# A decoder layer on one core: the last key tile scored ahead of the rest, values spread in one go, and TensorE's cross-attention without a loop

## The chip, the core and the metric

The kernel runs on one core of a Trainium2 chip. Five engines work side by side, each with its own program: TensorE (PE in the profile, its weight loads PEld), VectorE (DVE), ScalarE (ACT), GpSimd (POOL) and SyncE (SP), which here only issues loads. They wait for each other by semaphores. The metric is the time of one execution in microseconds.

## What is computed

A post-norm decoder layer in 32-bit floats: self-attention, cross-attention over a context of 1500 rows, and a feed-forward part of eight experts. The change touches only cross-attention, whose core in the reference is:

```python
def _mha(q, k, v):                     # q: x (32, 56, 256); k and v: ctx (32, 1500, 256)
    qh = q.reshape(B, Sq, HEADS, hd).transpose(0, 2, 1, 3)      # 16 heads of 16
    kh = k.reshape(B, Sk, HEADS, hd).transpose(0, 2, 1, 3)
    vh = v.reshape(B, Sk, HEADS, hd).transpose(0, 2, 1, 3)
    scores = jnp.einsum('bhqd,bhkd->bhqk', qh, kh) / math.sqrt(hd)
    causal = jnp.arange(Sk)[None, :] <= jnp.arange(Sq)[:, None] + (Sk - Sq)
    scores = jnp.where(causal[None, None], scores, MASKED_BIAS)
    attn = jax.nn.softmax(scores, axis=-1)
    return jnp.einsum('bhqk,bhkd->bhqd', attn, vh).transpose(0, 2, 1, 3).reshape(B, Sq, D)

x = _layernorm(x + _mha(x, ctx_2048, ctx_2048))
```

Only the last 55 keys of a row can be masked.

## The kernel before

`self_attention`, `cross_attention` and `feed_forward` run one after the other. `cross_attention` treats 32 batches. A pass of its loop (`body(i)`, i from 0 to 15) treats two of them, par 0 and par 1. Passes 0 and 15 (`NB`) stand apart in the code, passes 1 to 14 are a loop on every engine (`Fori`, L780 for TensorE, L894 for VectorE); SyncE has a loop too.

A batch has `HR` = 12 halves h. A half treats four heads (two units j of two heads) and 500 of the 1500 keys, given by k, rr and g of `half_round(h)`; g goes from 0 to 2 (`NU` = 3) and is the third of the keys. The halves with g = 2 (h = 2, 5, 8 and 11) hold the keys that can be masked; they are called masked halves here. What the engines do in a half:

- **Scores** (`maxima_scores`, L687, two per half): queries against 500 keys, with the queries along the partitions. They serve only to find the row maxima, and belong to a job three halves ahead (`LEAD` = 3). Their result goes into one of three PSUM banks in turn (`RING1`, `bank_free`), and TensorE waits until VectorE has read what was there three units before. The units of a pass are the 48 scores, four turns and the finish; as 53 is no multiple of three, the first two scores of a pass wait for the last two maxima of the pass before.
- **Keys** (`keys`, L716): the same products with the keys along the partitions, four tiles of 125 keys for two units, 8 matmuls. They use the 64 rows of the array that belong to this rr; the scores of the same half use the other 64, except just behind a masked half.
- **Values** (`values`, L746, 16 matmuls): the exponentials of the half before last times the spread values, on all rows.
- **Shift** (`shift`, L732, two per half): adds minus the maximum to the products of keys, on the rows of the keys. Behind it ScalarE takes the exponentials (L908).

In the profile each of these 32-bit matmuls has two instructions, the shift one.

VectorE takes the maxima of the scores (`maximum`, L802; with the tail, L804, in masked halves), replaces the masked products of the last key tile (`mask`, L819 and L823), and reduces the maxima of a head group to the number that is subtracted (`largest`, L813, at h = 3 and h = 9). GpSimd splits this number into two parts (`split`, L601 and L604), TensorE turns them at h = 4 and h = 10 (`turn_max`, L696), and ScalarE places them. In par 0 TensorE also turns the attended values of the pass before (`finish`, L702, at h = 6), and VectorE divides and normalizes them in small steps behind the maxima (`FINAL`; the variance at h = 8, L856), for which GpSimd takes a power (`deviation`, L619).

GpSimd also spreads the values: `widen` (L613 and L615, six pieces) copies a loaded batch into `ctx_ones`, beside columns of ones. It does so in two lots of three pieces. The values of par 1 are spread behind `deviation`, those of the next pass's par 0 as soon as SyncE's load of them (`load_natural`, 1.5 MB, issued at the end of the first batch) has landed. What TensorE waits for in a half stands in these lines:

```python
keys:    pe.wait_ge(s_ex, ...)        # exponentials of the half that held this bank
shift:   if g == NU - 1: pe.wait_ge(s_tm, ...)      # the mask of this half
values:  if h < NU: pe.wait_ge(s_cx, ...)           # spread values, first three halves of a batch
turn:    pe.wait_ge(s_lo, ...)                      # the split
```

## Time and profile before

| | us |
|---|---|
| Median of three executions | 1816.47 (1812.13 to 1821.13) |
| The profiled execution, its own time | 1818.34 |
| Its span in the profile | 1816.5 |
| Self-attention, about | 0 to 230 |
| Cross-attention, about | 230 to 1256 |
| Feed-forward, about | 1256 to 1816 |
| TensorE busy in the span | 1415.5 (78%) |
| VectorE busy | 1113.0 (61%) |
| ScalarE busy | 608.0 (33%) |
| GpSimd busy | 491.1 (27%) |

Busy times are of one profiled execution. The end of a matmul is modelled, so starts are the safer marks. A row of the view in order of time gives the start in us from the start of the span, the time in us, the engine, the line, what is written from what, and in brackets the idle time of the engine just before, with what ended it. "issue" there means that the engine waited for nothing that the profile shows. The granted clock of TensorE is given as a share of full speed, 2.4 GHz; 0.5 is its lower level of 1.2 GHz.

### The profile page before, as it was taken

The numbers are of one execution on the slowest core, as the hardware profiler recorded it, in microseconds if no ns is written. First come the engines' busy times: TensorE is split into PE (matmuls) and PEld (weight loads), VectorE is DVE, ScalarE is ACT, GpSimd is POOL, SyncE is SP. The second block draws the span as 40 slices with busy tenths as digits, with TensorE's granted clock in tenths as the row PEclk, the third lists the DMA queues.
The fourth block names the chain that finished last, engine by engine and source line by source line (L and its number), as shares of the span: only waits on it lengthen the run. The fifth ranks groups of instructions, "written<-read, shape, count | busy, mean of one in ns | idle before, by whom it ended". The sixth has DMA issues, their size and how long they took to land. (4 is left out here: it accounts for less than half of the span.)

```text
span 1816.5 us, 57965 instructions
## 1 busy us (share of the span) xinstructions
PE 1415.5 (78%) x23828; PEld 1013.5 (56%) x23828; DVE 1113.0 (61%) x2487; ACT 608.0 (33%) x949; POOL 491.1 (27%) x922
## 2 busy tenths in 40 slices
PE   5677588887887878788788787887767877877876
PEld 2444366676776667677677666775333534434433
DVE  1777466565565556556556555662487497586585
ACT  1233133333333333333333333333422424224221
POOL 2544222112121121211212112120044254253243
PEclk9777689898998999989899899998878988978987
DMA  7100013332322332333232233223310000000000
GB/s 211 38 0 0 1 49 109 109 99 71 122 87 95 114 93 90 97 110 99 71 122 87 95 114 93 90 79 117 93 35 1 11 0 1 11 0 0 10 1 11
DMA packets 68652, 119.77 MB, mean 66 GB/s; under 512 B 2508, under 2 KB 56908, under 8 KB 68300
## 3 DMA queue, kind: packets, MB, share of 16 engines
q1 hardware_dynamic: 68428, 116.28, 20.1%
q8 instruction: 202, 3.31, 0.8%
q14 instruction: 22, 0.18, 0.0%
HBM read 114.43 MB, written 1.84 MB: 64 GB/s over the span
## 5 line engine op out<-in xcount | busy, mean ns | idle before, releaser
L802 DVE TENSOR_REDUCE mx<-ps 112x1 f32<-112x500 f32 (+1 forms) x768 | 488.9, 653 | 416.0 <-PE ps L687 416.0
L908 ACT ACTIVATE probsT<-ps 125x896 f32<-125x896 f32 x384 | 352.2, 917 | 605.8 <-PE ps L732 602.3
L687 PE MATMUL ps<-ctxT,qbd 32*112 32x500 f32 x1536 | 491.0, 684 | 64.9 <-issue 43.6
L716 PE MATMUL ps<-qbd,ctxT 32*125 32x112 f32 x6144 | 456.1, 290 | 0.5 <-issue 0.5
L716 PEld LDWEIGHTS ps<-qbd,ctxT 32*125 32x125 f32 x6144 | 410.0, 199 | 3.2 <-issue 0.9
L732 PE MATMUL ps<-mT,sel 32*125 32x448 f32 x768 | 187.0, 483 | 77.7 <-DVE ps L823 77.3
L746 PE MATMUL ps<-probsT,ctx_ones 125*32 125x56 f32 x12288 | 242.2, 222 | 0.6 <-ACT probsT L908 0.5
L1231 PE MATMUL ps<-u_stacked,step 128*128 128x448 f32 x384 | 148.3, 476 | 83.0 <-DVE gated L1457 58.5
L746 PEld LDWEIGHTS ps<-probsT,ctx_ones 125*32 125x32 f32 x12288 | 183.0, 114 | 45.7 <-issue 8.0
L1442 DVE TENSOR_TENSOR weighted<-gated,we 128x448 f32<-128x448 f32 x192 | 205.4, 1071 | 0.5 <-PE ps L1214 0.5
L687 PEld LDWEIGHTS ps<-ctxT,qbd 32*112 32x112 f32 x1536 | 148.5, 185 | 98.1 <-issue 52.0
L1321 ACT ACTIVATE silu<-ps 128x448 f32<-128x448 f32 x192 | 103.9, 544 | 295.3 <-PE ps L1231 295.1
L1114 POOL TENSOR_TENSOR acc<-acc,weighted 128x448 f32<-128x448 f32 x144 | 165.6, 1151 | 111.3 <-DVE weighted L1442 111.3
L1231 PEld LDWEIGHTS ps<-u_stacked,step 128*128 128x128 f32 x384 | 71.2, 217 | 166.4 <-ACT silu L1321 92.6
L1457 DVE TENSOR_TENSOR gated<-silu,ps 128x448 f32<-128x448 f32 x192 | 117.6, 612 | 63.1 <-ACT silu L1321 62.0
L732 PEld LDWEIGHTS ps<-mT,sel 32*125 32x125 f32 x768 | 72.8, 186 | 118.5 <-DVE ps L823 96.7
L615 POOL COPY ctx_ones<-ctxN 125x480 f32<-125x480 f32 x192 | 111.9, 583 | 0.0
L1205 PE MATMUL ps<-x2T,w 128*128 128x448 f32 x192 | 103.5, 673 | 5.9 <-ACT silu L1321 5.2
L601 POOL TENSOR_TENSOR nm_split<-nm,unit 112x4 fp32r<-112x4 f32 x64 | 13.2, 206 | 342.5 <-DVE nm L813 342.2
L613 POOL TENSOR_TENSOR ctx_ones<-ctxN,unit 125x32 f32<-125x32 f32 x192 | 45.9, 239 | 159.9 <-DMA ctxN<-in_ctx 149.5
L619 POOL TENSOR_TENSOR rs<-va,mh 128x1 f32<-128x1 f32 x16 | 8.8, 548 | 224.5 <-DVE va L856 224.5
L1205 PEld LDWEIGHTS ps<-x2T,w 128*128 128x128 f32 x192 | 44.6, 239 | 41.8 <-issue 30.6
(143 smaller groups left out, 1340.4 us busy)
## 6 DMA issues: line engine op xcount, KB each, us to landing
ctxT<-in_ctxT SPq DMA_DIRECT2D x64, 750.0 KB, 4.5
ctxN<-in_ctx SPq DMA_DIRECT2D x32, 1500.0 KB
step_raw<-in_b13T SPq DMA_DIRECT2D x4, 768.0 KB, 5.0
acc<-in_b13T SPq DMA_DIRECT2D x4, 768.0 KB, 4.9
xT<-in_xT SPq DMA_DIRECT2D x1, 1792.0 KB, 9.3
X<-in_x SPq DMA_DIRECT2D x2, 896.0 KB
out<-ends SPq DMA_DIRECT2D x32, 56.0 KB
w<-in_w13T SPq DMA_DIRECT2D x1, 1536.0 KB, 8.4
```

What stands on the lines that cost most here:

```text
L615: nc.gpsimd.tensor_copy(cX[:, par, t, 1:H, 0:DH], nat[:, par, t, 1:H, :]).then_inc(s_cx, 1)
L687: nc.tensor.matmul(ps[0:PR, bank, 0:UN], qbd[rows, npar, k, :, :].rearrange("p h n -> p (h n)"), cT[rows, npar, k, u * UN:(u + 1) * UN], s ...
L716: last = nc.tensor.matmul(ps[0:KT, 2 * (h % 2) + j, t * PR:(t + 1) * PR], cT[rows, par, k, at:at + KT], qbd[rows, par, k, :, :].rearrange( ...
L732: nc.tensor.matmul(ps[0:KT, 2 * (h % 2) + j, 0:RG * PR], sel[rows, :], mT[rows, k:k + 1, :].to_broadcast([32, RG, PR]), start=False, stop= ...
L746: last = nc.tensor.matmul(ps[32 * c:32 * c + 32, O, (2 * k + rr) * T:(2 * k + rr + 1) * T], w, pT[:, h % 3, c // 2, t * PR + c % 2 * T:t * ...
L802: nc.vector.reduce_max(mx[:, p, u:u + 1], ps[0:PR, bank, 0:free], AX.X).then_inc(s_mx, 1)
L908: nc.scalar.activation(pT[:, h % 3, :, :], ps[0:KT, bank:bank + 2, 0:RG * PR], ACT.Exp).then_inc(s_ex, 1)
L1114: nc.gpsimd.tensor_tensor(acc[0:w, f, :], acc[0:w, f, :], wt[0:w, n % RING, :], ALU.add).then_inc(s_ac, 1)
L1205: nc.tensor.matmul(ps[:, hb(f) + v, 0:CT], w13[:, v, k, f * P:(f + 1) * P], xT[:, k, :, :, 0:T], start=(k == 0), stop=False, skip_group_ch ...
L1231: last = nc.tensor.matmul(ps[:, hb(f) + v, 0:CT], step13[:, v, e, f * P:(f + 1) * P], um[:, v, e, :], start=False, stop=True, skip_group_c ...
L1442: v.tensor_tensor(wt[:, n % RING, :], pg[:, n % 3, :], we[:, FE[n][1], :], ALU.mult).then_inc(s_wg, 1)
L1457: v.tensor_tensor(pg[:, n % 3, :], si[:, n % 2, :], ps[:, hb(f) + 1, 0:CT], ALU.mult).then_inc(s_pg, 1)
```

## The change

Three edits, all in `cross_attention`.

1. In a masked half TensorE's order is keys of tile 3, values, scores, keys of tiles 0 to 2, shift. The wait for the mask moves from the shift to the keys of tiles 0 to 2. On VectorE the mask stands ahead of the first maximum of the half and not behind it. Other halves keep their order; `attend` only gathers the calls of `values`.
2. Passes 1 to 14 of TensorE are written out one after the other, a Python loop in the place of `Fori`. The other engines keep their loops.
3. GpSimd spreads all six pieces in one lot, each time where the first three stood, and so the second and the fourth `split` of a pass stand behind six pieces and not behind three.

```diff
@@ GpSimd
-                    widen(i, 1, first_half)
+                    widen(i, 1, range(PIECES))
                     split(i, 2)
-                    widen(i, 1, second_half)
...
-                        widen(i + 1, 0, first_half)
+                        widen(i + 1, 0, range(PIECES))
                         split(i, 4)
-                        widen(i + 1, 0, second_half)
@@ TensorE
-                def keys(i, par, h):
+                def keys(i, par, h, tiles):
                     k, rr, g = half_round(h)
-                    if not (isinstance(i, int) and i == 0 and par == 0 and h < 2):
+                    last_first = g == NU - 1
+                    if last_first and 0 in tiles:
+                        pe.wait_ge(s_tm, i * 8 + par * 4 + h // NU + 1)
+                    elif not (isinstance(i, int) and i == 0 and par == 0 and h < 2):
                         pe.wait_ge(s_ex, i * 2 * HR + par * HR + h - 1)
-                    for t in range(4):
+                    for t in tiles:
...
-                                qbd[...], start=(t == 0), stop=False,
+                                qbd[...], start=(t == (3 if last_first else 0)), stop=False,
...
                 def shift(i, par, h):
-                    if g == NU - 1:
-                        pe.wait_ge(s_tm, i * 8 + par * 4 + h // NU + 1)
...
+                def attend(i, par, h, first):
+                    if h >= 2:
+                        values(i, par, h - 2)
+                    elif not (first and par == 0):
+                        values(i - 1 + par, 1 - par, HR + h - 2)
...
+                            if h % NU == NU - 1:
+                                keys(i, par, h, (3,))
+                                attend(i, par, h, first)
                             if not (last_body and par == 1 and h >= LEAD):
                                 for j in range(PG):
                                     maxima_scores(i, par, h, j, first)
-                            keys(i, par, h)
-                            if h >= 2:
-                                values(i, par, h - 2)
-                            elif not (first and par == 0):
-                                values(i - 1 + par, 1 - par, HR + h - 2)
+                            if h % NU == NU - 1:
+                                keys(i, par, h, (0, 1, 2))
+                            else:
+                                keys(i, par, h, (0, 1, 2, 3))
+                                attend(i, par, h, first)
                             shift(i, par, h)
...
-                with pe.Fori(1, NB) as i:
+                for i in range(1, NB):
                     body(i, False, False)
@@ VectorE
                             for j in range(PG):
+                                if j == 0 and h % NU == NU - 1:
+                                    mask(i, par, h)
                                 if scored:
                                     maximum(i, par, h, j)
                                 if j == 0:
-                                    if h % NU == NU - 1:
-                                        mask(i, par, h)
```

TensorE's program in a masked half inside the loop, before. Here `qbd,ctxT` are the keys (L716), `ctxT,qbd` the scores (L687), `probsT,ctx_ones` the values, `mT,sel` the shift; a register instruction or ISA reckons the value that a wait needs, and L729 is the wait for the mask.

```order
L687 MATMUL ps<-ctxT,qbd 112x500
L673 REGISTER_ALU
L687 MATMUL ps<-ctxT,qbd 112x500
L711 REGISTER_ALU
L716 MATMUL ps<-qbd,ctxT 125x112 x8
L740 ISA
L746 MATMUL ps<-probsT,ctx_ones 32x56 x16
L729 ISA
L732 MATMUL ps<-mT,sel 125x448 x2
```

The same half with the change, from the shift ahead of it to the keys of the next half:

```order
L731 MATMUL ps<-mT,sel 125x448 x2
L717 MATMUL ps<-qbd,ctxT 125x112 x2
L745 MATMUL ps<-probsT,ctx_ones 32x56 x16
L684 MATMUL ps<-ctxT,qbd 112x500 x2
L717 MATMUL ps<-qbd,ctxT 125x112 x6
L731 MATMUL ps<-mT,sel 125x448 x2
L684 MATMUL ps<-ctxT,qbd 112x500 x2
L717 MATMUL ps<-qbd,ctxT 125x112 x8
```

The keys are split 2 and 6, the scores stand behind the values, and the register instructions are gone, as every wait now has a constant.

TensorE's program at the start of the loop before, where every branch leads back to; ahead of it stands the last shift of a pass and behind it the first scores of the next. With the change the shift is followed by the scores, as in the rows above.

```order
L732 MATMUL ps<-mT,sel 125x448 x2
L780 UNCONDITIONAL_BRANCH
L780 ISA
L687 MATMUL ps<-ctxT,qbd 112x500
L673 REGISTER_ALU
L687 MATMUL ps<-ctxT,qbd 112x500
```

The branch and the loop's register go.

GpSimd's program in the loop, from the third piece of the values of par 1 on, before (the power of L619 and two and a half pieces stand ahead of it):

```order
L615 COPY ctx_ones<-ctxN 125x2x15x16
L597 REGISTER_ALU
L601 TENSOR_TENSOR nm_split<-nm,unit 112x4
L604 TENSOR_TENSOR nm_split<-nm,nm_split 112x4
L613 TENSOR_TENSOR ctx_ones<-ctxN,unit 125x2x16
```

and with the change, from the sixth piece on:

```order
L613 TENSOR_TENSOR ctx_ones<-ctxN,unit 125x2x16
L615 COPY ctx_ones<-ctxN 125x2x15x16
L597 REGISTER_ALU
L601 TENSOR_TENSOR nm_split<-nm,unit 112x4
L604 TENSOR_TENSOR nm_split<-nm,nm_split 112x4
L629 ISA
```

The split (L601 and L604) has moved behind the three pieces that followed it.

## Rows read from the trace of the kernel before

**Rows 1.** Waits of TensorE, 150 to 1240 us: total, times, longest

```profile
PE ps L732 <- DVE ps L823: 77.3, 124, 0.7
PE ps L687 <- issue: 43.6, 13, 3.7
PE ps L696 <- POOL nm_split L604: 38.6, 59, 2.0
PE ps L687 <- DVE y L836: 12.2, 15, 0.8
```

**Rows 2.** Branches of two loops, by line: duration ns min/median/max, first and last start

```profile
L780 PEldq COMPARE_BRANCH  x14: 79/3426/3851, 351.1 to 1193.7; - x14
...
L894 DVEq COMPARE_BRANCH  x14: 50/56/63, 350.2 to 1192.9; - x14
```

**Rows 3.** TensorE in order of time: start us, us, instruction, idle before

```profile
700.12 0.47 PE L732 MATMUL ps<-mT,sel 32*125 32x448 f32 x2
...
702.64 0.47 PE L732 MATMUL ps<-mT,sel 32*125 32x448 f32 x2 [0.66 <-DVE ps L823]
702.95 0.67 PE L687 MATMUL ps<-ctxT,qbd 32*112 32x500 f32 x2
...
704.13 0.60 PE L746 MATMUL ps<-probsT,ctx_ones 125*32 125x56 f32 x32
704.66 0.47 PE L732 MATMUL ps<-mT,sel 32*125 32x448 f32 x2
706.82 0.32 PE L696 MATMUL ps<-cst,nm_split 112*128 112x112 f32 x1 [1.69 <-POOL nm_split L604]
```

**Rows 4.** VectorE in order of time, the same masked half

```profile
701.34 0.62 DVE L802 TENSOR_REDUCE mx<-ps 112x1 f32<-112x445 f32 x1
...
702.01 0.08 DVE L804 DVE_READ_ACCUMULATOR2_ANT mx<- 112x1 f32 x1
702.04 0.06 DVE L819 MEMSET seen<- 128x1 f32 x1
...
702.62 0.18 DVE L852 BATCH_NORM_AGGREGATE mv<-st 128x2 f32<-128x6 f32 x1
702.72 0.59 DVE L802 TENSOR_REDUCE mx<-ps 112x1 f32<-112x445 f32 x1
...
703.35 0.15 DVE L856 TENSOR_SCALAR va<-mv 128x1 f32<-128x1 f32 x1
703.98 0.68 DVE L802 TENSOR_REDUCE mx<-ps 112x1 f32<-112x500 f32 x1 [0.48 <-PE ps L687]
```

**Rows 5.** GpSimd in order of time

```profile
703.58 0.55 POOL L619 TENSOR_TENSOR rs<-va,mh 128x1 f32<-128x1 f32 x1 [13.63 <-DVE va L856]
704.10 0.24 POOL L613 TENSOR_TENSOR ctx_ones<-ctxN,unit 125x32 f32<-125x32 f32 x1
...
706.27 0.21 POOL L601 TENSOR_TENSOR nm_split<-nm,unit 112x4 fp32r<-112x4 f32 x1
...
732.22 0.24 POOL L613 TENSOR_TENSOR ctx_ones<-ctxN,unit 125x32 f32<-125x32 f32 x1 [10.39 <-DMA ctxN<-in_ctx]
```

**Rows 6.** TensorE in order of time, second batch and end of the pass

```profile
712.79 0.47 PE L732 MATMUL ps<-mT,sel 32*125 32x448 f32 x2 [0.69 <-DVE ps L823]
...
735.31 0.31 PE L696 MATMUL ps<-cst,nm_split 112*128 112x112 f32 x1 [0.25 <-POOL nm_split L604]
...
737.25 0.47 PE L732 MATMUL ps<-mT,sel 32*125 32x448 f32 x2
...
745.60 0.97 PE L746 MATMUL ps<-probsT,ctx_ones 125*32 125x56 f32 x32
```

**Rows 7.** Busy us (and count) by engine, clock, DMA, three stretches

```profile
678.90:684.00 5.10, 5.08 (x74) 4.64 (x74) 1.31 (x3) 0.92 (x1) 0.00 (x0) 0.53 0.37 127
684.60:706.00 21.40, 17.54 (x443) 14.38 (x439) 14.21 (x44) 8.58 (x11) 2.83 (x9) 1.00 0.24 81
707.00:711.50 4.50, 4.50 (x76) 3.95 (x75) 1.60 (x4) 1.18 (x2) 1.92 (x5) 0.62 0.01 4
```

More of the change, by code:

```diff
@@ L621, in body @@
                 def body(i, first, last):
-                    first_half, second_half = range(PIECES // 2), range(PIECES // 2, PIECES)
                     split(i, 1)
@@ L717, in keys @@
                                 ps[0:KT, 2 * (h % 2) + j, t * PR:(t + 1) * PR], cT[rows, par, k, at:at + KT],
-                                qbd[rows, par, k, :, :].rearrange("p h n -> p (h n)"), start=(t == 0), stop=False,
+                                qbd[rows, par, k, :, :].rearrange("p h n -> p (h n)"), start=(t == (3 if last_first else 0)), stop=False,
                                 skip_group_check=True)
-                            if g == NU - 1 and t == 3:
+                            if last_first and t == 3:
                                 last.then_inc(s_st, 1)
@@ L754, in body @@
                         for h in range(HR):
+                            if par == 0 and h == 0 and first:
+                                pe.wait_ge(s_sel, 2)
                             if h in MU and not (last_body and par == 1 and h == MU[1]):
@@ L761, in body @@
                                     maxima_scores(i, par, h, j, first)
-                            if par == 0 and h == 0:
-                                if first:
-                                    pe.wait_ge(s_sel, 2)
-                            keys(i, par, h)
-                            if h >= 2:
-                                values(i, par, h - 2)
-                            elif not (first and par == 0):
-                                values(i - 1 + par, 1 - par, HR + h - 2)
+                            if h % NU == NU - 1:
[3 more added lines that the diff above has]
+                                attend(i, par, h, first)
                             shift(i, par, h)
```

## The prediction

> **What bounds the kernel now.** I read the waits of TensorE first [rows 1], then the branches [rows 2], then one loop pass in order of time, engine by engine [rows 3 to 6], and last the granted clock of its stretches [rows 7]. In cross-attention TensorE is the engine that everybody waits for. Its own idle time has four named causes [rows 1]: the mask of VectorE ahead of the shift (77.3 us, 124 times), "issue" ahead of the scores (43.6 us, 13 times), the split maxima of GpSimd ahead of the turn (38.6 us, 59 times), and the division (12.2 us, 15 times). The 13 issue waits are the 13 taken branches of TensorE's loop: its branch has a median of 3426 ns over 14 (the shortest, 79 ns, is the one not taken), while VectorE's has 56 ns [rows 2]. Behind long idle time the granted clock also stays low: 0.53 of full speed (nearly all of it the 1.2 GHz level) in the 5.1 us behind a branch and 0.62 in the 4.5 us behind the long wait for GpSimd, but 1.00 in the stretch between them, whose waits are 0.7 us long [rows 7]. So a removed gap counts more than its length: about 5.1 x 0.47 = 2.4 us at most behind a branch, 4.5 x 0.38 = 1.7 us behind GpSimd's wait; I take 2.1 and 1.4, since the first matmuls of a restart have nothing to catch up with.
>
> I time a half (24 per pass of the loop, 12 per batch) from the start of the shift ahead of it, S. In the rows of a masked half [rows 3]: shift 700.12, the stalled shift 702.64, scores 702.95, values 704.13. So from S to the values of the next half it takes 4.01 us. The other plain masked halves of the pass take 3.9 to 4.2 (the rows of the view go on in the same way); I take 4.06.
>
> **Part 1, the last key tile first.** No work is removed from a masked half; its 8 matmuls of keys become 2, then 16 of values, then the scores, then 6. The stall (0.66 us here) goes. Three things come instead. (a) The scores no longer run beside the shift ahead of them. Scores now start at S + 0.31 (the shift holds the rows, 702.64 to 702.95) + 0.30 (one key tile, an estimate from the 0.29 us of a key matmul) + 0.53 (values, 704.13 to 704.66) = S + 1.14; call this X [rows 3]. (b) VectorE finishes the maxima of this half so much later. It starts one 1.03 us after the scores (702.95 to 703.98), the next after another 0.70 (701.34 to 702.04), and one is complete with its tail 0.75 after its start (701.34 to 702.09) [rows 3, 4]. (c) The ring has three banks: the second score of the next half takes the bank of this half's first. It is free at X + 1.03 + 0.75 + 0.06 for the release = X + 1.84, while TensorE would be there at X + 1.1. Everything behind it in TensorE's program waits with it: keys, values, shift, and through them ScalarE. The values of the next half follow 1.18 later (702.95 to 704.13): S + 1.14 + 1.84 + 1.18 = 4.16 us, against 4.06. The mask itself is hidden: VectorE is free for it at S + 1.2 (701.34) even where normalization steps sit ahead of it, and it needs 0.5 (702.04 to 702.62) [rows 4], so it is over at X + 0.6, under the wait of (c). Of the eight masked halves of a pass five are plain (one stands ahead of the division, one at the end of the pass, and one ahead of the long wait for GpSimd; they are reckoned below): 16 passes x 5 x 0.10 = **+8 us**. If the wait (c) is fully hidden it would be 80 x -0.6 = -48, if both scores wait for both maxima 80 x 0.7 more = +56; I take the reckoned value, as all its terms stand in one stretch of rows.
>
> Two side effects. The maxima that feed the turns at the fifth half of each batch are no later, while TensorE gets there later: of the short waits for GpSimd (38.6 less 15 x 1.7 and one of 1.3, so 12 us) I take **-8** [rows 1]. And ahead of the division the last masked half already holds back the scores: the wait of 12.2 us shrinks, by 0 to 12, I take **-8** [rows 1].
>
> **Part 2, no loop on TensorE.** The branch wait goes, mean 43.6 / 13 = 3.35 us [rows 1, 2]. What is late next is VectorE: the first two scores of a pass take the banks of the last two maxima of the pass before, which part 1 has made later. The second is scored at X + 1.03 + 0.70 + 0.75 + 0.06 = X + 2.54, its values 1.18 later: S + 4.86. Now it is 737.25 to 745.60 = 8.35, and 8.54 with the mean branch [rows 6]. Gain 3.7, and 2.1 less 1.0 already inside it of slow clock [rows 7], so 4.8 x 13 = **-63 us**. The two transitions that had no branch lose 0.45 each: **+1**. The register instructions ahead of the waits go too; they lie ahead of halves that now wait at (c), so nothing for them. The loops of VectorE, ScalarE and GpSimd remain. Row first: VectorE's branch costs 56 ns [rows 2]. The Trainium skill (Runtime: NRT & Kernel Launch, Instruction fetch mechanics) says that a taken branch whose target lies outside the fetched two pages stalls the engine, and that code without branches streams with its block crossings mostly hidden. By that rule a VectorE body that outgrows its window would put a stall where TensorE's was and void this term; the row shows that it has not, and the change adds nothing to that loop.
>
> **Part 3, values spread in one go.** GpSimd's split of the maxima for the turn at the eleventh half of the first batch now stands behind six pieces, not three. Its chain starts on VectorE, and part 1 moves it: maxima of the ninth half from X + 1.03, second from X + 1.83 (0.70, and 0.10 for the aggregate, 702.62 to 702.72), variance 0.63 later (702.72 to 703.35) and 0.15 long, X + 2.61 [rows 4]; GpSimd starts 0.08 later, 0.52 for its power, then twice 2.17 (704.10 to 706.27 are three pieces), then 0.55 to the turn (706.27 to 706.82): X + 8.10 = S + 9.24 [rows 3, 5]. Now 700.12 to 706.82 = 6.70. 15 x 2.54 = **+38 us**. TensorE stands at the turn from X + 4.0: a gap of 4.1 us instead of 1.69, longer than a branch, so I charge the clock like behind a branch, 0.7 more: **+10** (0 to +15) [rows 7].
> The turn in the second batch of a pass waits likewise, behind data that landed at 732.22, 19.43 us behind the shift at 712.79 [rows 5, 6]; I take 19.6. Six pieces and the split: 19.6 + 4.34 + 0.55 = 24.5. TensorE gets there 22.3 behind that shift today (735.31 less the wait of 0.25) [rows 6], and 0.7 + 3 x 0.1 later by part 1: wait 1.1 to 1.2 us, now 0.25. 15 x 0.85 = **+13** (0 to +25, as landing varies; a gap of 1.1 lowers no clock, if it goes like those of 0.7). The spread values are read only in the next pass, behind 745.60, and are ready 8 us before that. Issues of the loads keep their places in SP's queue; the load that waits for the spread values has them before its own turn.
>
> **The sum.** +8 - 8 - 8 - 63 + 1 + 38 + 10 + 13 = -9 us. Self-attention and the feed-forward keep their code. The profiled execution took 1818.34 us (span 1816.5), 1.9 above the median of three, 1816.47. Forecast 1818 - 9 = 1809, and against the median 1808: the savings of part 2 are eaten by part 3, and part 1 exchanges one wait for another.
>
> **Rivals.**
> 1. The maxima are hidden after all (0.20). If a score of one pair can wait while the rest of TensorE's work is in flight, (c) vanishes: -40 more, about 1770. For it: the row group of the waiting score is free. Against: a wait holds all that is queued behind it.
> 2. The maxima become the bound (0.17), the case on the slow side. VectorE is busy in 61% of the span; a masked half asks it for 0.5 + 1.4 us, and the next half's maxima queue behind. Its place is the second score behind a masked half. From 0.2 us per masked half over my 4.16 on it decides the sign (18 us over 95 halves); at 4.5 it is 95 x 0.34 = +32: 1840.
> 3. GpSimd's two late splits cost more (0.08): landing at the late end and a low clock behind both, 15 x 1.8 = +27: 1835.
> 4. The straight program does not do what it says (0.05): TensorE still waits for instructions. Straight passes stand at both ends of the loop without any such idle time over 0.5 us [rows 1]; were the 44 us to remain, with their clock, the time would be 1808 + 60 = 1868.
>
> **How the numbers follow.** The forecast holds 0.50, with a range of its own of 1793 to 1823. A change of 0.5% (9 us) is about what a measurement of this kernel can tell. Below 1807: 0.22 of the forecast's half and all of rival 1, so 0.42. Within: 0.27 from the forecast. Above 1826: 0.01 and rivals 2 to 4, so 0.31. Range 1770 to 1842.
>
> **What would show it.** Waits of TensorE: no issue group at the scores; the mask's group near nothing; a new group of scores waiting for the maxima (mx), about 0.7 us each time and some 120 times; the turn's group up from 38.6 to some 80 us, with single waits of 4.1; low clock behind those and not at the pass edges; a pass hardly shorter than before. It is wrong if the mx group is absent, or if the turns wait as long as before.

## The result, and the profile after

The changed kernel takes 1877.95 us (median of 4, 1875.28 to 1879.56) against 1817.33 (median of 4, 1812.13 to 1821.13): ratio 1.0334, interval 1.0304 to 1.0364. It is 3.3% slower; the forecast was 1808, and its range ended at 1842. A ratio leaves out runs more than 1.5% above the fastest of their kernel, and so it can differ a little from the quotient of the medians.

The page of the changed kernel: busy time by engine, and TensorE's busy tenths and granted clock in 40 slices.

```profile
span 1877.8 us, 56705 instructions
...
PE 1567.4 (83%) x23828; PEld 1081.8 (58%) x23828; DVE 1118.6 (60%) x2487; ACT 608.0 (32%) x949; POOL 491.5 (26%) x922
...
PE   5676699998998988989998899889668777877876
...
PEclk9778569889889988988988998995778988988987
```

TensorE has the same 23828 matmuls and is busy for 152 us more (1415.5 before). It does not do more; it does the same, in part at the lower clock. Another part comes without a lower clock: the runs with the splits ahead, further down, have nearly the full clock in either order, and TensorE is busy for far longer in the new one. Its waits, of 150 to 1320 us, answer to [rows 1]:

```profile
PE ps L693 <- POOL nm_split L604: 67.2, 20, 4.3
PE ps L684 <- DVE mx L811: 15.5, 31, 1.0
...
PE ps L684 <- DVE y L843: 2.3, 15, 0.2
...
PE ps L684 <- issue: 1.1, 1, 1.1
```

The mask's 77.3 us are gone, issue fell from 43.6 to 1.1, the division from 12.2 to 2.3, and the split rose from 38.6 to 67.2 with single waits of 4.3. The four of [rows 1] add to 172 us, the four above to 86, and yet the kernel is slower. Two things hide from this list. The wait for the maxima (mx) looks small because in the record the first score of the pair still runs while the second waits; it stands at the weight loads instead. The group of the page (line, names, shapes and count, then busy us and mean ns, then idle time before it and what ended most of it):

```profile
L684 PEld LDWEIGHTS ps<-ctxT,qbd 32*112 32x112 f32 x1536 | 165.1, 191 | 150.4 <-DVE mx L811 101.1
```

And time at the low clock is busy time. Stretches of the changed kernel, with busy us of the five engines (and counts), granted clock, DMA share and GB/s; first the first pass, then one pass from its long wait on, then the last pass:

```profile
238.70:306.10 67.40, 64.83 (x1273) 51.67 (x1268) 37.04 (x101) 23.11 (x29) 11.73 (x36) 0.79 0.22 66
...
741.30:751.70 10.40, 10.40 (x158) 8.46 (x147) 4.66 (x13) 2.75 (x3) 0.70 (x2) 0.50 0.29 97
751.70:778.90 27.20, 26.42 (x634) 20.34 (x630) 17.98 (x50) 10.76 (x14) 5.92 (x18) 1.00 0.29 99
778.90:782.50 3.60, 3.60 (x64) 3.21 (x58) 1.49 (x3) 1.25 (x2) 0.00 (x0) 0.53 0.44 161
1242.90:1310.30 67.40, 62.18 (x1219) 51.16 (x1214) 24.99 (x75) 22.51 (x28) 6.09 (x19) 0.73 0.08 28
```

The same first and last pass of the kernel before:

```profile
238.30:292.50 54.20, 47.82 (x1273) 39.75 (x1268) 36.64 (x101) 23.16 (x29) 11.71 (x36) 0.98 0.26 76
1196.00:1248.80 52.80, 46.68 (x1217) 39.23 (x1213) 24.60 (x75) 22.39 (x28) 6.08 (x19) 0.94 0.13 45
```

Behind the long wait TensorE is busy without a break for more than ten microseconds at 0.50. By the times at which the recorded clock changes, the level fell at 738.1, half a microsecond ahead of the turn, and was back at 751.8, 13.2 us behind it. In [rows 7] the stretch behind the long wait had 0.62 over 4.5 us, and the level was back 4.2 us behind the turn. The first and the last pass, for which I had forecast next to nothing, lost 13.2 and 14.6 us, at 0.79 and 0.73 instead of 0.98 and 0.94. The other fourteen lost 2.4 each. From the starts of the shifts, means over passes 1 to 14, in us:

| stretch of a pass | before | changed | difference | forecast |
|---|---|---|---|---|
| edge: last half of a pass, first two of the next | 11.70 | 7.78 | -3.9 | -4.8 |
| four plain masked halves with the halves behind them | 18.33 | 19.75 | +1.4 | +0.4 |
| halves 6 to 8 of the first batch (finish, division) | 8.19 | 7.76 | -0.4 | -0.5 |
| fifth halves of both batches (turns) | 5.24 | 4.55 | -0.7 | -0.5 |
| halves 9 to 11 of the first batch (late split) | 9.44 | 12.84 | +3.4 | +2.5 |
| the three halves behind that | 7.00 | 10.10 | +3.1 | +0.8 |
| halves 8 and 11 of the second batch | 4.58 | 4.14 | -0.4 | +0.9 |
| pass | 64.5 | 66.9 | +2.4 | -1.2 |

14 x 2.4 + 13.2 + 14.6 = 61, the difference of the spans (1877.8 - 1816.5).

A plain masked half of the changed kernel, TensorE in order of time, answers to [rows 3]:

```profile
759.61 0.47 PE L731 MATMUL ps<-mT,sel 32*125 32x448 f32 x2
759.92 0.36 PE L717 MATMUL ps<-qbd,ctxT 32*125 32x112 f32 x4
760.21 0.60 PE L745 MATMUL ps<-probsT,ctx_ones 125*32 125x56 f32 x32
760.75 0.68 PE L684 MATMUL ps<-ctxT,qbd 32*112 32x500 f32 x2
...
761.66 0.45 PE L731 MATMUL ps<-mT,sel 32*125 32x448 f32 x2
```

and all engines from there (the first maximum, its tail, the weights of the waiting score, the values):

```profile
761.96 0.62 DVE L809 TENSOR_REDUCE mx<-ps 112x1 f32<-112x445 f32 x1 [1.03 <-PE ps L684]
...
762.61 0.21 DVE L811 CUSTOM_DVE_ANT_0 junk<-ps,cst 112x55 f32<-112x55 f32 x1
762.75 0.08 DVE L811 DVE_READ_ACCUMULATOR2_ANT mx<- 112x1 f32 x1
...
762.88 0.17 PEld L684 LDWEIGHTS ps<-ctxT,qbd 32*112 32x112 f32 x1 [0.76 <-DVE mx L811]
...
763.95 0.45 PEld L745 LDWEIGHTS ps<-probsT,ctx_ones 125*32 125x32 f32 x32
```

The scores start at S + 1.14 as reckoned, the waiting score is released at S + 3.27 instead of S + 2.98, and the values follow at S + 4.34 instead of 4.16. The wait is where it was forecast to be. It is longer by 0.3: VectorE starts 1.21 us behind the scores and not 1.03, and a maximum with its tail takes 0.87 and not 0.75.

### The profile page after: what moved, and what is told of

Its sections match the earlier page's. It is cut to its first block and busy times, and to the rows that moved or that the text cites. A ratio compares the mean times of both kernels' runs of the same rounds, so it can differ in the third digit from the quotient of the medians.

```text
span 1877.8 us, 56705 instructions
## 1 busy us (share of the span) xinstructions
PE 1567.4 (83%) x23828; PEld 1081.8 (58%) x23828; DVE 1118.6 (60%) x2487; ACT 608.0 (32%) x949; POOL 491.5 (26%) x922
## 5 line engine op out<-in xcount | busy, mean ns | idle before, releaser
L684 PE MATMUL ps<-ctxT,qbd 32*112 32x500 f32 x1536 | 588.4, 709 | 28.1 <-DVE mx L811 15.5
L717 PE MATMUL ps<-qbd,ctxT 32*125 32x112 f32 x6144 | 509.3, 304 | 0.1
L717 PEld LDWEIGHTS ps<-qbd,ctxT 32*125 32x125 f32 x6144 | 450.6, 210 | 14.6 <-DVE ps L830 8.7
L745 PE MATMUL ps<-probsT,ctx_ones 125*32 125x56 f32 x12288 | 255.1, 230 | 0.2
L684 PEld LDWEIGHTS ps<-ctxT,qbd 32*112 32x112 f32 x1536 | 165.1, 191 | 150.4 <-DVE mx L811 101.1
L745 PEld LDWEIGHTS ps<-probsT,ctx_ones 125*32 125x32 f32 x12288 | 194.5, 119 | 48.0 <-issue 13.4
L731 PE MATMUL ps<-mT,sel 32*125 32x448 f32 x768 | 194.8, 502 | 0.0
L601 POOL TENSOR_TENSOR nm_split<-nm,unit 112x4 fp32r<-112x4 f32 x64 | 13.2, 206 | 381.5 <-DVE nm L820 381.5
L731 PEld LDWEIGHTS ps<-mT,sel 32*125 32x125 f32 x768 | 78.7, 200 | 22.8
L693 PE MATMUL ps<-cst,nm_split 112*128 112x112 f32 x64 | 21.5, 335 | 67.5 <-POOL nm_split L604 67.2
L619 POOL TENSOR_TENSOR rs<-va,mh 128x1 f32<-128x1 f32 x16 | 8.8, 548 | 237.7 <-DVE va L863 237.7
```

The lines of the kernel that those rows point to most:

```text
L684: nc.tensor.matmul(ps[0:PR, bank, 0:UN], qbd[rows, npar, k, :, :].rearrange("p h n -> p (h n)"), cT[rows, npar, k, u * UN:(u + 1) * UN], s ...
L717: last = nc.tensor.matmul(ps[0:KT, 2 * (h % 2) + j, t * PR:(t + 1) * PR], cT[rows, par, k, at:at + KT], qbd[rows, par, k, :, :].rearrange( ...
L731: nc.tensor.matmul(ps[0:KT, 2 * (h % 2) + j, 0:RG * PR], sel[rows, :], mT[rows, k:k + 1, :].to_broadcast([32, RG, PR]), start=False, stop= ...
L745: last = nc.tensor.matmul(ps[32 * c:32 * c + 32, O, (2 * k + rr) * T:(2 * k + rr + 1) * T], w, pT[:, h % 3, c // 2, t * PR + c % 2 * T:t * ...
```

## The experiments

The ratios are against the kernel before, measured beside each. First the three edits one by one and in pairs.

**Passes written out, nothing else.**

```diff
-                with pe.Fori(1, NB) as i:
+                for i in range(1, NB):
```

> TensorE's passes written out, nothing else. Theory A (the loss of the change sits in GpSimd's late split and in the low clock behind its long wait; the written-out passes work as forecast): the 13 branch waits of 3.35 us and 2.1 us of low clock behind each go, and the register instructions ahead of the waits too (about 1.5 us per pass): 1817 - 70 - 20, about 1730. Theory B (written-out code itself runs slower or keeps TensorE at the low clock, as in the first pass of the changed kernel): 1800 or more.

Measured: 1738.46 us, ratio 0.957 (0.951 to 0.963). Its waits (total, times, longest) and the low clock behind one of its waits for the split, from its start to its end:

```profile
PE ps L732 <- DVE ps L823: 76.1, 122, 0.7
PE ps L696 <- POOL nm_split L604: 47.2, 38, 2.0
```

```profile
436.90:440.30 3.40, 3.40 (x62) 3.02 (x62) 1.59 (x3) 0.22 (x1) 1.56 (x5) 0.50 0.02 5
```

A pass takes 58.8 us instead of 64.5. The edge gives back 5.0 of it (11.70 to 6.73), more than I had for the change, since no late maxima stand there. The halves behind the masked ones give back 1.4 in all (the fourth of the first batch 0.35, from 2.14 to 1.79), which is what the register instructions had cost, and the turns take 0.7 back by waiting longer for the split. The Trainium skill (Runtime: NRT & Kernel Launch, Instruction fetch mechanics) says that a branch to a target outside the fetched pages stalls and that code without branches streams: the run agrees, 14 passes of code without an issue wait in cross-attention. The time met theory A (about 1730); theory B is out.

**The order alone**, with the loop and the two lots: the diff of `keys`, `shift`, `body` and `mask` from above, and nothing else.

> The new order of the masked halves alone, with TensorE's loop and the two lots of spreading. Theory A (the wait of a score for the maxima takes the place of the mask's wait at a small loss, about 0.25 us per masked half): 1817 + 95 x 0.25, and up to 1 us per pass at GpSimd's split, about 1850; the wait for maxima at the pass edge hides behind the branch. Theory C (the order is what costs most): 1865 or more. If the mask's wait were simply gone: 1760.

Measured: 1934.57 us (median of 4, 1901.78 to 1946.85), ratio 1.054 (1.042 to 1.065). It is above theory A's 1850 and within theory C's "1865 or more", which names no upper end. In the profiled execution (1939.91) a pass takes 71.7 us. Its low clock is all over the pass, in stretches of 3 to 34 us, and the waits do not explain it: those for the split fell to 30.1 us, those for the maxima are 9.2. The mean granted clock of the whole execution is 0.825, in the fastest run 0.843, in the kernel before 0.884. So the order has a cost in the clock that I had in none of my theories at that size.

**One lot of spreading alone.**

```diff
-                    widen(i, 1, first_half)
+                    widen(i, 1, range(PIECES))
                     split(i, 2)
-                    widen(i, 1, second_half)
...
-                        widen(i + 1, 0, first_half)
+                        widen(i + 1, 0, range(PIECES))
                         split(i, 4)
-                        widen(i + 1, 0, second_half)
```

> Spreading in one lot alone. Theory A (a wait of about 4 us is followed by 12 us at the low level of the clock, not 4 us): 15 x (2.2 of wait + 5 - 1.4 of low clock) = +87, about 1900. Theory C (the clock cost is the 0.7 us that was forecast): 15 x 2.9, about 1860.

Measured: 1905.05 us, ratio 1.049 (1.044 to 1.055). The total met theory A, its reason did not hold. The wait for the split in the first batch became 3.9 us long (4.2 in the last pass), and the low clock behind it stayed short: the level is back 4.8 to 6.4 us behind the turn, not 12. What filled the sum is the second batch: its eleventh half went from 2.73 to 4.74 us, by the wait for values that land late, and the half behind it from 2.52 to 3.17.

```profile
PE ps L693 <- POOL nm_split L604: 98.9, 59, 4.2
```

**Passes written out and the order.** The changed kernel with the two lots of spreading (the last diff reversed).

> The change without its spreading: passes written out and the new order. Theory A: against the changed kernel the wait at the split is 2.2 us shorter and the low clock behind it some 3 us cheaper, 15 times, so 1878 - 78, about 1800; against the written-out passes alone it is some 30 to 60 slower. Theory B or C (code or order is the cause): 1850 or more.

Measured: 1825.38 us (10 runs, 1803.74 to 1837.37), ratio 1.004 (1.000 to 1.007). The long waits for the split take 2.1 us here, as with the passes written out alone (2.0; 1.7 in the kernel before). Neither side of the expectation was met: theory A had 1800, B or C 1850 or more. The low clock behind these waits is again long:

```profile
444.70:456.40 11.70, 11.70 (x171) 9.57 (x174) 4.97 (x13) 2.18 (x4) 2.36 (x7) 0.50 0.24 76
```

So the length of the wait is not what makes it long. Behind the same 2 us the old order has low stretches of 3.4 to 6.8 us in twelve of fifteen passes and none in three. In the new one the level comes back only 11.5 to 13.6 us behind the turn in ten passes, 3.5 to 7.0 behind it in four, and in one pass it does not fall. So the order alone does not fix the length here. The runs of this kernel lie 34 us apart, and their mean clock goes along: 0.882 in the fastest, 0.861 in the slowest.

**Passes written out and one lot.**

The kernel before with the diff of the one lot, above, and:

```diff
-                with pe.Fori(1, NB) as i:
+                for i in range(1, NB):
```

> The change without its new order: passes written out and one lot of spreading. Theory A (the low clock lasts 10 to 14 us behind a wait only in the new order, and 3 to 6 in the old): 1738 + 15 x (2.2 + 0.5) for the first batch + 15 x (2.0 + 1.5) for the second, about 1830. Theory H (the length of the wait alone makes the low clock long): 15 x 3 more, about 1875.

Measured: 1825.06 us, ratio 1.005 (1.003 to 1.008). The turn behind the long wait, the one in the second batch, and the low clock behind the first, from its start to its end:

```profile
711.17 0.29 PE L693 MATMUL ps<-cst,nm_split 112*128 112x112 f32 x1 [4.20 <-POOL nm_split L604]
...
741.59 0.29 PE L693 MATMUL ps<-cst,nm_split 112*128 112x112 f32 x1 [2.74 <-POOL nm_split L604]
```

```profile
711.80:715.30 3.50, 3.50 (x66) 3.12 (x61) 1.58 (x3) 0.50 (x2) 0.00 (x0) 0.51 0.02 5
```

4.2 us of waiting and only 3.5 us of low clock; in all fifteen passes the level is back 3.6 to 5.2 us behind the turn. Theory A as foretold, H is out. The one lot costs 87 us here, of which the second batch has the larger part (its last two halves 9.12 us against 5.54).

| | old order | new order |
|---|---|---|
| loop, two lots | 1817 | 1935 |
| loop, one lot | 1905 | not run |
| written out, two lots | 1738 | 1825 |
| written out, one lot | 1825 | 1878 |

Both other edits lose, each 87 us beside the written-out passes; together they lose 140 and not 174.

**Is it the idle time?** Five matmuls fill the long wait of the changed kernel.

```diff
                     bank = bank_free(i, (par, h, "m"), first, begun)
+                    if (par, h) == (0, MU[1]) and i > 0:
+                        for n in range(5):
+                            nc.tensor.matmul(ps[:, bank, 0:CT], C("ident"), cst[:, 0:CT], start=True, stop=True)
```

> The changed kernel with five matmuls of 128 x 448 (the result is overwritten and used by nobody; they are extra work, about 0.75 us each) ahead of TensorE's wait for the split at the eleventh half, so that the 4.3 us are not idle. Theory A (the idle time is what lowers the clock, and the new order only keeps it low for longer): no low clock behind that wait, halves eleven to one cost 7 us instead of 10.1, 15 times: 1878 - 47, about 1830. Theory D (the new order lowers the clock by itself, with or without the idle time): 1870 to 1880.

Measured: 1819.78 us (10 runs, 1807.5 to 1840.45), ratio 0.999 (0.996 to 1.003), 58 us below the changed kernel by work that nobody needs. Thirteen of its fourteen loop passes, then all fourteen of the changed kernel, by the same view:

```profile
305.00:1130.00 825.00, 793.09 (x17028) 597.90 (x17028) 490.16 (x1385) 304.45 (x388) 158.72 (x479) 0.97 0.31 99
```

```profile
306.00:1243.00 937.00, 858.46 (x18276) 668.61 (x18268) 533.07 (x1499) 328.53 (x420) 172.17 (x518) 0.89 0.28 95
```

The clock is 0.97 and not 0.89, and the three halves behind the wait take 6.7 us instead of 10.1. The idle time is what lowers the clock; theory D (the order alone lowers it) is out for the written-out passes. A much shorter wait can do it too: behind one of 1.07 us, at the split of the second batch, this kernel has 13.7 us of low clock, behind others of the same length none. This kernel's first pass, ahead of any fill, is as slow as the changed kernel's (70.3 and 67.4 us).

**The splits ahead of the spreading.** The changed kernel with another order on GpSimd:

```diff
                     split(i, 1)
                     if not first:
                         deviation(i - 1)
+                    split(i, 2)
+                    if not first:
                         pool.wait_ge(s_pv, i * 2 * HR)
                     widen(i, 1, range(PIECES))
-                    split(i, 2)
...
                     split(i, 3)
                     if not last:
+                        split(i, 4)
                         pool.wait_ge(s_pv, i * 2 * HR + HR)
                         widen(i + 1, 0, range(PIECES))
-                        split(i, 4)
```

> The changed kernel with the splits of the maxima ahead of the spreading, still in one lot. Theory A: the wait of 4.3 us and the low clock behind it both go: 1878 - 15 x (4.3 + 3.3), about 1765. Theory D (the order lowers the clock anyway): the wait alone goes, 1878 - 65, about 1813.

Measured: 1728.45 us, ratio 0.954 (0.949 to 0.959): 150 us less than the changed kernel, 37 more than theory A had foretold, of which 27 are the slow first and last pass, which went as well. Its loop passes have a clock of 0.99:

```profile
292.00:1104.00 812.00, 789.11 (x18264) 611.34 (x18260) 530.54 (x1499) 326.82 (x420) 175.34 (x518) 0.99 0.34 109
```

**The scores ahead, and only the masked tile moved.** Passes written out, two lots, and in masked halves:

```diff
+                            if not (last_body and par == 1 and h >= LEAD):
+                                for j in range(PG):
+                                    maxima_scores(i, par, h, j, first)
                             if h % NU == NU - 1:
                                 keys(i, par, h, (3,))
                                 attend(i, par, h, first)
-                            if not (last_body and par == 1 and h >= LEAD):
-                                for j in range(PG):
-                                    maxima_scores(i, par, h, j, first)
-                            if h % NU == NU - 1:
                                 keys(i, par, h, (0, 1, 2))
```

> Passes written out, two lots of spreading, and in a masked half the order scores, keys of tile 3, values, keys of tiles 0 to 2, shift: the scores stay ahead, only the masked tile moves. Theory E (what costs in the new order is that the scores come behind the values, so that the maxima come late and TensorE waits for them): no wait for maxima, the masked half 2.2 us instead of 2.5, and the low clock as short as with the passes written out alone (1738): about 1710. Theory F (any split of the keys costs, by the lost overlap of row groups): 1740 to 1800.

Measured: 1755.4 us, ratio 0.968 (0.963 to 0.973). Theory F. There is no wait for the maxima, and still a masked half takes 2.56 to 2.77 us against 2.52 in the old order; the wait for the mask is down to 0.2 us each, and the six keys behind the values cost what it gave. The low clock is mixed: behind six of the fifteen long waits for the split there is none, behind four 3.4 us, and behind five 10.2 us, one of them here:

```profile
442.30:452.50 10.20, 10.20 (x150) 7.60 (x154) 4.85 (x15) 2.75 (x3) 0.75 (x3) 0.50 0.29 93
```

That is 4.3 us per wait in the mean, near the old order's 3.4 and far from the 9.3 of the order with its scores behind the values. So the scores behind the values go with most of the long low clock, but the split of the keys alone can have it too.

**The same with one lot and the splits ahead of it** (the last two diffs together).

> As the run before, with the values spread in one lot and the splits ahead of it. The 15 long waits at the split (2.0 us) and the low clock behind them go too: 1710 - 15 x (1.7 + 1.4), about 1665 by theories A and E; 1710 or more if the low clock stays or the late spreading holds up the loads.

Measured: 1713.57 us, ratio 0.944 (0.941 to 0.947). The step from the run before, 42 us, is near the 45 expected, and the loop has no low clock at all; the total lies at 1710 and not at 1665 because the run before had missed its own 1710.

**The old order, written out, splits ahead of one lot.** The kernel before with the diffs of `Fori` and of the splits.

> Passes written out, the old order of the masked halves, spreading in one lot with the splits ahead of it. Against the same kernel with the new order (1728) this tells what the order costs with no long wait near it. Theory A: a masked half and the one behind it take 4.3 us instead of 4.95 in the new order, less what the other halves give back: 1738 - 15 x (2.0 + 1.4), about 1690. Theory G (the order costs only where the clock is low): 1725 or more.

Measured: 1694.75 us (1691.47 to 1696.0), ratio 0.932 (0.927 to 0.937), as theory A had it; the fastest kernel of the study, 122 us under the one before. Its waits:

```profile
PE ps L730 <- DVE ps L821: 79.5, 124, 2.4
PE ps L694 <- DVE mx L800: 25.9, 46, 0.6
...
PE ps L694 <- POOL nm_split L604: 9.2, 14, 0.7
```

The mask's 79.5 us are all there and the kernel is 34 us faster than with the new order (1728), where they are gone. A pass takes 55.9 us here and 58.0 in the mean with the new order. One pass of the latter has 20.5 us of low clock and takes 65.4; its usual pass takes 57.2. So about 1.3 us per pass are the price of the order by itself. For the same matmuls of the loop TensorE is busy for 668 us here and for 789 with the new order (the row above, at 0.99):

```profile
291.60:1074.30 782.70, 667.91 (x18273) 553.07 (x18261) 527.27 (x1499) 328.30 (x420) 175.43 (x518) 1.00 0.37 113
```

**Half of the maxima.** The changed kernel with two lots; VectorE reads the first half of each score tile, the rest is left out of the maxima.

```diff
-                    nc.vector.reduce_max(mx[:, p, u:u + 1], ps[0:PR, bank, 0:free], AX.X).then_inc(s_mx, 1)
+                    nc.vector.reduce_max(mx[:, p, u:u + 1], ps[0:PR, bank, 0:free // 2], AX.X).then_inc(s_mx, 1)
```

> The new order with passes written out and two lots (1825), where VectorE takes each maximum over the first half of its columns; the rest of the maxima is left out. Theory A (behind a masked half TensorE waits for two maxima): each is about 0.25 us shorter, the half behind a masked one 2.6 instead of 2.85, the one behind the finish some 0.5 less: 16 x (7 x 0.25 + 0.5) = -36, about 1790, and less low clock behind the split. If row groups and not the maxima hold TensorE: 1815 to 1825.

Measured: 1777.46 us, ratio 0.977 (0.970 to 0.983), 48 under the same kernel with whole maxima. The half behind a masked one takes 2.59 to 2.65 instead of 2.82 to 2.86 in three of four plain places (2.70 instead of 2.88 in the fourth), that behind the finish 3.02 instead of 3.49. TensorE does wait for VectorE there. But the low clock behind the split is as long as it was, against that part of theory A:

```profile
435.90:447.40 11.50, 11.50 (x173) 9.60 (x174) 3.47 (x13) 2.22 (x4) 2.35 (x7) 0.50 0.24 77
```

**The changed kernel with half of the maxima** (the same edit, one lot).

> The changed kernel with each maximum over half of its columns, the rest left out. Theory A: as above -36, and if it is TensorE's waits for the maxima that keep the clock low, the low stretches behind the 4.3 us shrink from 11.7 to about 4 us: another -50, about 1790. If the clock stays low for as long: about 1840.

Measured: 1832.1 us (10 runs, 1818.14 to 1856.2), ratio 1.008 (1.004 to 1.011). 46 less than the changed kernel, near the 1840 of the second expectation. The level is back only 13 to 18 us behind the turn in ten passes, 3.8 to 4.2 us behind it in five; in the changed kernel it was thirteen and two. Shorter waits for the maxima do not make the low clock short. A kernel of this order without any such wait was not run.

**One masked half back in the old order, and one alone moved.** In the changed kernel the twelfth half of the first batch, the first masked half behind the long wait (it begins 3.2 us behind the turn), goes back; and the reverse. The waits for the mask on TensorE and its place on VectorE follow `moved` as well.

```diff
+def moved(par, h):
+    return h % NU == NU - 1 and (par, h) != (0, HR - 1)       # the other kernel: == (0, HR - 1)
...
-                            if h % NU == NU - 1:
+                            if moved(par, h):
                                 keys(i, par, h, (3,))
```

> The changed kernel with one masked half back in the old order: the twelfth of the first batch, the one right behind the wait of 4.3 us. Theory I (the low clock lasts 11 to 13 us because that half, still at the low level, leaves TensorE with little side by side): low stretches of about 3 us as in the old order, 1878 - 15 x 4.3, about 1815. Theory J (the order of all the halves together decides): 1865 or more.

> The reverse: written-out passes and one lot of spreading (1825), and only the twelfth half of the first batch in the new order. Theory I: low stretches of 11 us behind the long wait, 1825 + 15 x 4.3 less what later waits give back, about 1875. Theory J: 1825 to 1835.

Measured: 1901.07 us, ratio 1.047 (1.045 to 1.050), and 1829.56 us, ratio 1.006 (1.004 to 1.008). The low clock from the turn behind the long wait to its end, first with that half back in the old order, then with it alone moved:

```profile
673.20:678.20 5.00, 5.00 (x73) 4.42 (x75) 1.59 (x3) 1.09 (x2) 0.00 (x0) 0.50 0.02 3
```

```profile
710.90:723.00 12.10, 12.10 (x173) 9.77 (x175) 4.97 (x13) 2.24 (x4) 0.70 (x2) 0.50 0.23 73
```

Theory I is right about the clock: one half, the next behind that of the turn, decides between 5.0 and 12.1 us behind the turn. It does so in all fifteen passes of each (4.8 to 6.5, and 12.1 to 13.7). The wait ahead is the same, and in the passes shown the level fell at nearly the same point of it, 1.8 and 1.6 us ahead of the turn:

```profile
673.19 0.42 PE L698 MATMUL ps<-cst,nm_split 112*128 112x112 f32 x1 [4.25 <-POOL nm_split L609]
```

```profile
710.87 0.42 PE L698 MATMUL ps<-cst,nm_split 112*128 112x112 f32 x1 [4.21 <-POOL nm_split L609]
```

And both totals missed theory I by 86 and 45 us, and came out at the numbers of theory J for another reason. The turn of the second batch is tied to the load, whose values GpSimd spreads ahead of the split. What TensorE gains in the clock it waits there: with the half back, the two halves behind it take 3.66 us instead of 6.97, and the last two of the pass 7.88 instead of 4.40; then the low clock behind this second wait reaches into the next pass (its first half 4.94 instead of 3.48). With the half moved it is the mirror image: 6.97 against 3.67, and 5.38 against 9.12. With the half moved and with none moved a pass takes the same 65.0 us. That suggests that in kernels with one lot ahead of the split the load sets the length of a pass, and that low clock ahead of it is partly free; no run varied the load.

## Why the prediction was wrong, point by point

1. **What bounds the kernel**: right. TensorE's idle time and the clock behind it were the right places. What I did not see is that a row of the clock belongs to the order of the instructions behind the wait: both rows of low clock in [rows 7] were of the old order.
2. **Part 1, a plain masked half, 4.16 us against 4.06**: the mechanism was right, the size off. Measured 4.34 in the row above; four of them cost 1.4 us per pass where I had 0.4. The terms that were mis-sized are (b), the start of the first maximum, 1.21 behind the scores and not 1.03, and the maximum with its tail, 0.87 and not 0.75. I had taken the tail from a row in which VectorE was already running behind another one. Half of the maxima gave back 48 us, which confirms the wait; the price of the order with hardly any low clock is 34 us (1728 against 1695), 1.3 us in a pass without any. The signs foretold were mixed: the group of the maxima stands at the weight loads (101.1 us) and is small at the matmuls (15.5), and the turn's group came to 67.2 us where some 80 were forecast.
3. **The side effects**: the turns gave 0.7 and the finish 0.4 us per pass, forecast 0.5 and 0.5. Right.
4. **Part 2, no branches**: -3.9 us per edge, forecast -4.8; alone it gives 78 us in all, since the register instructions count too wherever no later wait eats them. The forecast had nothing for them and was right in that for the changed kernel, not for the edit. The wait for the maxima at the edge is as reckoned, and some edges still carry low clock (0.53 in 3.6 us, above).
5. **Part 3, the wait of the late split**: S + 9.24 forecast. The turn is at 738.60 behind scores at 730.14, 8.46 where I had 8.10, and the wait 4.26 where I had 4.1. Right but for the same start of VectorE. **The step that failed is the charge for the clock behind this wait: "so I charge the clock like behind a branch, 0.7 more".** The three halves behind it lost 3.1 us per pass. In thirteen of the fifteen passes the level came back only 11.9 to 14.9 us behind the turn, where behind a branch it had been 5; in the other two it had fallen already 2.8 and 2.9 us ahead of the turn and came back 4 us behind it. The runs show that the charge was about right for the old order (written out, the longer wait of one lot cost 0.4 us per pass beyond its own length, with 3.5 us of low clock) and wrong for the new one that the same change brings. Two edits were priced each against the kernel before; their product was in neither price.
6. **The second batch's split, +0.85**: the opposite, -0.4. TensorE came 4 us later, 3.2 of them in the two halves at the low clock, and no longer waited for the load. Where the order is the old one the wait is there, 2.74 us and more than the 1.1 that I had. That a wait of 1.1 lowers no clock did not hold throughout either: behind one of 1.07 us in the filled kernel the low clock lasted 13.7 us.
7. **First and last pass**: forecast +1 for the two transitions and the parts' share; measured +27.8. They had the new order and low clock for 20 us and more. No term stood for them. How shaky their clock is shows in the first pass: 67.4 us in the changed kernel, 55.6 in two others with the same TensorE program there (written out with the new order and two lots, and the one with the splits ahead). In all of them the low level had begun in self-attention. It lasted to 263.7 in the changed kernel, to 239.0 and 237.6 in those two, and to 240.0 in the kernel before.

With the terms as measured: 14 x 2.4 + 27.8 = 61. The rivals named the right places (the second, that the maxima become the bound; the third, GpSimd's splits and the clock) and priced both too low; the third's 1.8 us per pass for a low clock behind both waits was little more than half of what one alone cost (3.1).

**What stays open**: why one masked half with its scores behind the values keeps the clock low for more than twice as long. TensorE's busy share is full in either. The number of matmuls that it starts does not tell the two apart: 14.3 per us in the long stretch of the last pair (173 in 12.1) and 14.6 in the short one (73 in 5.0); with the written-out old order it was 18 to 19 (62 in 3.4, 66 in 3.5). Open is also why the same code behind the same wait has short stretches in some passes and long ones in others, as with two lots in the new order.

## What to carry to other kernels

Price a new wait together with the code that runs behind it: the low clock behind the same wait ended 5 us or 12 us behind it by the order of a single half. An order that hides one engine's wait by making another's input late has to be reckoned around the ring to where the late result is wanted; here the mask's 77 us could be removed and the kernel was 34 us slower for it. What is short and waited for (a split of 0.5 us) goes ahead of what is long and not (4.3 us of spreading), and a change in several parts is worth running part by part: one of the three was worth 78 us, hidden under the other two.

## What the runs showed of the hardware

- A taken branch on TensorE over a body of this size costs 3.4 us, on VectorE 0.06 [rows 2]; the register instructions ahead of waits cost TensorE 0.1 to 0.4 us in each half behind a masked one.
- Five useless matmuls of 128 x 448 in a wait of 4.3 us made the kernel 58 us faster (1819.78 against 1877.95).
- Behind the same wait of 4.2 us the clock stayed at 1.2 GHz for 5 or for 12 us, by the order of the matmuls in one half that begins 3.2 us behind it, with TensorE busy throughout.
- A score waiting for a bank is nearly invisible among the waits of the matmuls (15.5 us) and plain among those of the weight loads (101.1 us).
- Waits of 2.0 us were followed by the 1.2 GHz level in twelve of fifteen passes (passes written out alone), one of 1.07 us by 13.7 us of it (the filled kernel), and waits of 0.7 us by none [rows 7].
